# A new operation order at the image boundary, both value tiles ahead of q and k, with moved buffers and two banks for the row maxima

**Trace summary.** The page is one execution under the profiler, slowest core; times in us unless marked ns, Lnnn a source line. Parts: engine busy times, 40 slices in busy tenths (PEclk is TensorE's granted clock), DMA queues, the critical chain, the costliest instruction groups (busy, mean ns, idle before and its releaser), DMA issues.

```text
span 6231.1 us, 91139 instructions
## 1 busy us (share of the span) xinstructions
PE 4863.4 (78%) x30180; PEld 3035.4 (49%) x30180; DVE 4701.6 (75%) x8351; ACT 4546.7 (73%) x6907; POOL 401.7 (6%) x133
## 2 busy tenths in 40 slices
PE   4343778886888868887888868887888868885888
PEld 2000345653556435653656535563556535562566
DVE  3676689976899678976889769886898769984443
ACT  3886579956998479956999479976899569983223
POOL 3000300011000300011000300002000200000000
PEclk7555789987999879997999879997899979997999
DMA  1001200012000110012000120012000120011000
GB/s 62 7 9 38 75 9 18 12 53 67 16 16 35 60 39 16 14 55 67 14 16 12 57 63 18 16 54 68 9 18 14 51 69 14 18 36 37 9 11 9
DMA packets 104798, 199.90 MB, mean 32 GB/s; under 512 B 36632, under 2 KB 41656, under 8 KB 100184
## 3 DMA queue, kind: packets, MB, share of 16 engines
q1 hardware_dynamic: 104280, 193.56, 10.1%
HBM read 110.61 MB, written 82.05 MB: 31 GB/s over the span
## 4 chain that ended last, share of the span: by engine, by line
DVE 30%; issue 23%; PE 18%; ACT 18%; POOL 5%; DMA 3%; SPq 1%; DVEq 0%; ACTq 0%; POOLq 0%
ACT work L923 11%; DVE MX L1482 9%; PE PS L527 6%; DVE M L1333 5%; DVE arena L1411 5%; PE PS L493 4%; ACT work L941 3%; DVE work L1325 3%; POOL RN L2012 3%; DVE work L1293 3%; DVE work L1317 2%; ACT work L948 2%; PE PS L465 2%; PE PS L436 1%; ACT arena L913 1%
## 5 line engine op out<-in xcount | busy, mean ns | idle before, releaser
L923 ACT ACTIVATE work<-arena,T 128x1024 bf16<-128x1024 f32 x1792 | 2039.6, 1140 | 90.8 <-DVE T L1280 61.5
L527 PEld LDWEIGHTS PS<-V,work 128*128 128x128 f32 x16384 | 2016.7, 195 | 119.7 <-ACT work L948 29.2
L527 PE MATMUL PS<-V,work 128*128 128x129 f32 x16384 | 2046.0, 279 | 22.4 <-ACT work L948 22.4
L1482 DVE TENSOR_REDUCE MX<-PS 128x1 f32<-128x512 f32 x2048 | 1408.2, 688 | 548.7 <-PE PS L493 539.4
L948 ACT ACTIVATE work<-PS 128x1024 f32<-128x1024 f32 x1024 | 1039.6, 1015 | 414.8 <-PE PS L511 414.7
L493 PE MATMUL PS<-KP,QP 96*128 96x512 bf16 x2048 | 853.1, 417 | 464.4 <-DVE MX L1482 435.0
L1411 DVE SCALAR_TENSOR_TENSOR arena<-PS,work 128x1024 f32<-128x1024 f32 x512 | 625.0, 1221 | 192.8 <-ACT work L941 192.8
L493 PEld LDWEIGHTS PS<-KP,QP 96*128 96x128 bf16 x2048 | 201.0, 98 | 1037.6 <-DVE MX L1482 960.7
L511 PE MATMUL PS<-QP,KP 99*128 99x512 bf16 x2048 | 621.8, 385 | 70.8 <-ACT work L948 39.1
L913 ACT ACTIVATE arena<-PS 128x1024 f32<-128x1024 f32 x512 | 520.9, 1017 | 162.8 <-PE PS L436 161.7
L1333 DVE MAX8 M<-work 128x8 f32<-128x1024 f32 x512 | 625.6, 1222 | 3.0
(11 more groups left out here) (180 smaller groups left out, 3968.3 us busy)
## 6 DMA issues: line engine op xcount, KB each, us to landing
scr<-work SPq DMA_DIRECT2D x96, 256.0 KB
work<-scr SPq DMA_DIRECT2D x128, 192.0 KB, 2.7
work<-in_x SPq DMA_DIRECT2D x16, 1024.0 KB, 5.2
arena<-in_x SPq DMA_DIRECT2D x8, 2048.0 KB, 11.0
scrX<-arena SPq DMA_DIRECT2D x8, 2048.0 KB, 14.2
XR<-scrX SPq DMA_DIRECT2D x64, 256.0 KB, 2.7
out<-YO SPq DMA_DIRECT2D x64, 256.0 KB, 2.1
scrL<-work SPq DMA_DIRECT2D x24, 512.0 KB, 15.0
```

What stands on the lines that cost most here:

```text
L527: last = mm(PS[:, 5 + i // 2, 136 * (i % 2):136 * (i % 2) + 129], P1[:, (16 * j + k) % 3, t, 128 * i:128 * i + 128], V1[:, mt, :], start=( ...
L923: A(JKA[:, m % 2, :], scores(h, i), ACT.Sign, scale=-1.0, bias=T[:, h % 2, i:i + 1], accum_out=CA[:, h % 2, i:i + 1]).then_inc(s["ca"], 1)
L1482: V.reduce_max(MX[:, c % 2, i, w:w + 1], PS[:, 4, :], AX.X).then_inc(s["mr"], 1)
```

**Starting point.**

| what | value |
|---|---|
| time, median of 3 runs | 6230.21 us (6226.1 to 6232.63) |
| the profiled execution's own time | 6232.92 us |
| its span | 6231.1 us |
| granted TensorE clock, mean | 0.885 |
| TensorE (PE) busy | 4863.4 us, 78% |
| VectorE (DVE) busy | 4701.6 us, 75% |
| ScalarE (ACT) busy | 4546.7 us, 73% |
| GpSimd (POOL) busy | 401.7 us, 6% |
| chain of waits, by engine | DVE 30%, issue 23%, PE 18%, ACT 18%, POOL 5%, DMA 3% |

**Computes.**

```python
# layer 0, on the four 32 x 32 wavelet bands ll, lh, hl, hh of x
q, k, v = conv1x1(ll, qkv_w) in 8 heads of 16; q, k = l2norm(q), l2norm(k)
attn = clip(q @ k.T * 16**-0.5, -32, 32)            # 1024 x 1024 per head
attn = softmax(where(attn in the top 512 of its row, attn, -1e9))
ll_out = group_norm(conv1x1(attn @ v, proj_w))
y = silu(group_norm(depthwise3x3(high)));  high_out = high + alpha * group_norm(conv1x1(y, pw_w))
out = x + 0.1 * iwt(ll + ll_out, high_out)
out = out + 0.1 * group_norm(conv1x1(gelu(group_norm(conv1x1(out, w1))), w2))
# layer 1, on 4096 pixels
q, k, v = Wq x + bq, Wk x + bk, Wv x + bv            # q and k have 16 channels
x = gamma * (Wo softmax(q @ k.T / 4) v + bo) + x
```

**Patch.** Buffers: `JA` (the exponentials of the first attention) moves from places 0 and 1 of `work` to two new places 12 and 13; `OC` and `OB` (the stored heads and their sums, read back) move from `work` to units 5 and 6 of `arena`. Loads: the first half of the next image is loaded once `dls` has passed, in the iteration of head 7, and no longer after all masks; the read-back of the first seven heads waits for `xg`. GpSimd waits for all threshold counts before it writes `DW`, and `LL` waits for the scores of head 6 and no longer for the read-back. Drain: the last five weighings of head 7 stand among the second attention's work. Maxima: the products of chunk 0 alternate between banks 4 and 6, and each waits for the reduction before the last. Order: inside `between` all four engines take their steps in a new order; both value tiles precede q and k, and the square norms precede `ffn1`.

```diff
--- before.py
+++ after.py
@@ -129,7 +129,7 @@
         identb = sb("identb", [128, 128], bf16)
         mhalf = sb("mhalf", [128, 128])
         arena = sb("arena", [128, 2 * NT, N0])
-        work = sb("work", [128, 12, N0])
+        work = sb("work", [128, 14, N0])
         diag = sb("diag", [128, 9 * NPE, 128])
         QP1 = sb("QP1", [128, N1], bf16)
         KP1 = sb("KP1", [128, N1], bf16)
@@ -194,7 +194,7 @@
         def places(a, n):
             return shelf[:, a * N0:(a + n) * N0]
 
-        JA, JD = work[:, 0:2, :], work[:, 2:4, :]
+        JA, JD = work[:, 12:14, :], work[:, 2:4, :]
         JKA = places(4, 1).bitcast(bf16).rearrange("p (a n) -> p a n", a=2)
         JKD = places(5, 1).bitcast(bf16).rearrange("p (a n) -> p a n", a=2)
         P1 = places(6, 3).rearrange("p (j t n) -> p j t n", j=3, t=2)
@@ -210,7 +210,7 @@
         w_v, w_oT = arena[:, 0, 0:128], arena[:, 0, 128:256]
         XQ, DL, GA = units(0, 4), arena[:, 4:7, :], units(7, 1)
         DL0, X1 = units(4, 1), units(12, 4)
-        OC, OB = places(11, 1), places(9, 1)
+        OC, OB = units(5, 1), units(6, 1)
         HF = units(4, 8).rearrange("p (o n) -> p o n", o=2)
         F2 = HF[:, 1, :]
         Q1 = units(8, 1)
@@ -220,6 +220,9 @@
 
         def bank2(k):
             return PS[:, 2 * k:2 * k + 2, :].rearrange("p a n -> p (a n)")
+
+        def maxbank(c, k):
+            return 6 if c == 0 and k % 2 else 4
 
         def scores(h, i):
             return arena[:, (h % 2) * NT + i, :]
@@ -326,6 +329,10 @@
                 for h in range(-1, NH + 1):
                     if l0 and h == NH - 1:
                         load_parts(b)
+                        if more:
+                            sp.wait_ge(s["dls"], (b + 1) * 48)
+                            sp.sem_inc(s["free"], 1)
+                            load_x(b + 1, 0)
                     if head(h):
                         sp.wait_ge(s["tpt"], b * NH + h + 1)
                         for p in range(3):
@@ -345,11 +352,9 @@
                         sp.wait_ge(s["st"], (b * NH + h + 1) * NT)
                         load_head(h + 3)
                     if l0 and h == NH - 1:
+                        sp.wait_ge(s["xg"], (b + 1) * 4)
+                        sp.sem_inc(s["free"], 1)
                         load_done(b, True)
-                        if more:
-                            sp.wait_ge(s["p"], (b + 1) * (NH * NT))
-                            sp.sem_inc(s["free"], 1)
-                            load_x(b + 1, 0)
                     if chunk(h):
                         store(a, h)
 
@@ -481,7 +486,9 @@
                 def maxima(c, k):
                     if not chunk(c):
                         return
-                    pe.wait_ge(s["mr"], a * 256 + c * 32 + k + 1)
+                    pe.wait_ge(s["mr"], a * 256 + c * 32 + k + (0 if c == 0 and k else 1))
+                    if c == 0 and k == 1 and l0:
+                        pe.wait_ge(s["de"], (b + 1) * 6)
                     if k == 0 and c == 0:
                         pe.wait_ge(s["qp1"], b * 192)
                         pe.wait_ge(s["v1c"], b * 8)
@@ -490,7 +497,7 @@
                     elif k == 0 and c == 1:
                         pe.wait_ge(s["mpt"], a * NCH + 2)
                     i, w = divmod(k, 8)
-                    mm(PS[:, 4, :], QP1[0:KS, c * 512 + 128 * i:c * 512 + 128 * i + 128], KP1[0:KS, 512 * w:512 * w + 512],
+                    mm(PS[:, maxbank(c, k), :], QP1[0:KS, c * 512 + 128 * i:c * 512 + 128 * i + 128], KP1[0:KS, 512 * w:512 * w + 512],
                        start=True, stop=True).then_inc(s["m"], 1)
 
                 def maxrow(c):
@@ -543,6 +550,10 @@
                         score(0, i)
                     for k in range(32):
                         maxima(0, k)
+
+                def last_weigh(h, i):
+                    if h == NH:
+                        weigh(h - 1, i)
 
                 def search(h):
                     maxima(h, 1)
@@ -613,18 +624,22 @@
                     l1_weigh(h - 1, 11)
                     maxima(h, 27)
                     score_t(h - 1, 5)
+                    last_weigh(h, 3)
                     l1_score(h - 1, 13)
                     maxima(h, 28)
                     l1_weigh(h - 1, 12)
                     maxima(h, 29)
                     score_t(h - 1, 6)
+                    last_weigh(h, 4)
                     l1_score(h - 1, 14)
                     maxima(h, 30)
                     l1_weigh(h - 1, 13)
                     maxima(h, 31)
                     score_t(h - 1, 7)
+                    last_weigh(h, 5)
                     l1_score(h - 1, 15)
                     l1_weigh(h - 1, 14)
+                    last_weigh(h, 6)
 
                 for h in range(-1, NH + 1):
                     if h == 0:
@@ -632,18 +647,21 @@
                     elif h >= 1:
                         search(h)
                     maxrow(h)
+                    last_weigh(h, 7)
                     l1_weigh(h - 1, 15)
-                    weigh(h - 1, 3)
-                    weigh(h - 1, 4)
-                    weigh(h - 1, 5)
+                    for i in range(3, 6):
+                        if h < NH:
+                            weigh(h - 1, i)
                     score(h + 1, 0)
                     l1_turn(h - 1)
                     l1_score(h, 0)
-                    weigh(h - 1, 6)
+                    if h < NH:
+                        weigh(h - 1, 6)
                     if h >= 0:
                         maxima(h + 1, 0)
                     score(h + 1, 1)
-                    weigh(h - 1, 7)
+                    if h < NH:
+                        weigh(h - 1, 7)
 
 
             def between(f, n, fin, opn):
@@ -728,7 +746,7 @@
                     g, h = divmod(i, 2)
                     if i == 0:
                         pe.wait_ge(s["ll"], n + 1)
-                        pe.wait_ge(s["vt"], n * 2 + 1)
+                        pe.wait_ge(s["vt"], n * 2 + 2)
                     else:
                         pe.wait_ge(s["sq"], n * 4 + i)
                     mm(PS[:, 4, :], w_qkv[:, 128 * g:128 * g + 128], LL[:, 512 * h:512 * h + 512], start=True, stop=True)\
@@ -754,7 +772,7 @@
                         if fin:
                             pe.wait_ge(s["y1"], f * NCH + 2)
                     else:
-                        pe.wait_ge(s["qn"], n * 4 + 4)
+                        pe.wait_ge(s["vt"], n * 2 + 1)
                     for m in range(4):
                         mt = 4 * h + m
                         last = mm(PS[:, 4, m * 128:m * 128 + 128], LL[:, mt * 128:mt * 128 + 128], w_qkv[:, 256:384],
@@ -802,17 +820,21 @@
                                   start=(k == 0), stop=(k == 2))
                     last.then_inc(s["pw"], 1)
 
+                conv(0, 0, 0)
+                values0(0)
+                conv(0, 0, 1)
+                values0(1)
+                qk0(0)
                 proj(0)
                 proj(1)
+                qk0(1)
                 group(0)
-                values0(0)
+                qk0(2)
                 ungroup(0)
-                conv(0, 0, 0)
-                qk0(0)
-                conv(0, 0, 1)
-                qk0(1)
+                qk0(3)
                 conv(0, 0, 2)
-                qk0(2)
+                squares()
+                conv(0, 1, 0)
                 ffn1(0)
                 ffn1(1)
                 ffn1(2)
@@ -826,46 +848,42 @@
                 ffn1(10)
                 ffn1(11)
                 ffn1(12)
-                qk0(3)
                 ffn1(13)
                 ffn1(14)
                 ffn1(15)
-                squares()
+                conv(0, 1, 1)
                 group(3)
-                conv(0, 1, 0)
+                conv(0, 1, 2)
                 ungroup(3)
-                conv(0, 1, 1)
-                conv(0, 1, 2)
+                spread(0)
+                spread(1)
                 ffn2(0)
                 ffn2(1)
                 ffn2(2)
+                group(1)
+                spread(2)
                 ffn2(3)
+                ungroup(1)
                 ffn2(4)
+                spread(3)
                 ffn2(5)
-                group(1)
                 ffn2(6)
-                ungroup(1)
-                spread(0)
-                spread(1)
                 ffn2(7)
-                spread(2)
                 points(0, 0)
-                spread(3)
                 points(0, 1)
                 group(4)
-                values0(1)
                 points(1, 0)
                 ungroup(4)
                 points(1, 1)
                 points(2, 0)
                 values1(0)
                 points(2, 1)
+                values1(1)
                 qk1()
                 group(2)
-                values1(1)
                 values1(2)
+                values1(3)
                 ungroup(2)
-                values1(3)
                 values1(4)
                 values1(5)
                 values1(6)
```

(137 more changed lines are left out.)

**Estimate beforehand.** The prediction took chains between engines, not one full engine, as the bound. Opening slots 84 us, last slot 22, inner boundaries 49 and first boundary 5 sum to 160 us: 6230 - 160 = 6070 us, range 6025 to 6120 us.

**Outcome.** New time over old: 0.9776, so faster.

The changed kernel takes 6090.41 us (median of 4 runs, 6084.73 to 6096.94), against 6230.99 us before on the same chip: 140.6 us less, a ratio of 0.9776 with a 95% interval of 0.9759 to 0.9793. It is faster, and inside the predicted range.

What follows compares the result with a forecast made beforehand.

Steps and rivals of the forecast that it cites:

- Seven opening slots, 12 us each: Chunk 0 row maxima: two banks save 0.70 us on about 17 exposed reductions, 12 us per slot, 84 us in seven.
- It would all count: End of opening slot: the 12 us saved is less than ScalarE's 18.08 us wait for transposed maxima, so none is lost.
- The last opening slot: Last slot, with no heads: all 32 chunk 0 reductions are exposed, giving 22 us.
- Each inner boundary 10 us shorter: Between images: early wavelet and filled TensorE idle time give 10 us per boundary; minus 3 us, 7 x 7 = 49 us.
- the projection would not move: Boundary: the projection still waits for the stored head, so its start stays and only what comes after can shrink.
- ScalarE's 8.54 us of idle time before gelu: Boundary, after the projection: this ScalarE wait was named as time that can shrink, part of the 10 us.
- Minus 3 us per image for wavelet passes: Last slot: GpSimd's earlier wavelet passes hold up VectorE, taking 3 us off each boundary's 10 us gain.
- The first boundary 5 us shorter: First image's boundary: a gain of perhaps 5 us.
- The other side: Boundaries: earlier GpSimd passes hold VectorE and new order adds waits, some 25 us each, giving 6250 us; slower 0.03.

**Why the time came out as predicted, and where the prediction missed.**

The main cause of the gain is the second PSUM bank for the row maxima of chunk 0. With that part alone the kernel took 6128.57 us against 6231.19 us, 102.6 of the 140.6 us. The other 38 us come from the earlier load and the new order of the boundary together.

Three names are used below. The opening slot is the first iteration of `slots`, in which the 32 maxima of chunk 0 are taken. The drain is the last one, which ends with the reciprocal of the last head's sums. The boundary reaches from there to ScalarE's first eviction of the next image's scores.

**Seven opening slots, 12 us each, forecast by "about 17 reductions times 0.70 us of VectorE idle time".** Right: 64.6 us became 52.7 us, 11.8 us each, and 52.5 us with the two banks alone. Reductions that started 1.40 us apart now come every 0.70 us. One bank made a round trip (product 0.61 us, reduction 0.69 us, about 0.10 us between them), and two banks put two items into it. The Trainium skill, page "PSUM — Partial Sum Buffer", section "Summary: rules for kernel authors", says to aim a matmul at another bank than the one being read and to guard by bank. The new kernel does this, and in this trace it is worth 0.70 us per reduction.

**It would all count, because ScalarE waited 18.08 us at the end of the slot.** Right: that wait is 7.63 us now, 10.5 us less, and did not reach zero.

**The last opening slot, which has no heads: 22 us for all 32 reductions.** Right: with the boundary before it, it took 124.9 us instead of 146.4 us, 21.5 us less; with the two banks alone it took 123.6 us.

**Each inner boundary 10 us shorter.** The size was right (115.9 to 105.5 us), the mechanism only in part, so the size is partly luck. The forecast held that the projection would not move. It moved back by 3.3 us, to 12.6 us after the drain's end, since convolution and values are queued ahead of it. Two VectorE operations of the norm behind it, of 2.26 and 2.05 us beside GpSimd's passes, now take 0.16 us each; the forecast had named the second. It also counted on ScalarE's 8.54 us of idle time before gelu. That wait only fell to 6.74 us, while a new wait of 9.59 us stands before the feed-forward. In the image in question gelu starts 53.1 us after the drain's end instead of 56.4 us, silu 71.4 instead of 76.1 us, the pointwise products 76.4 instead of 81.6 us, and the first score eviction comes after 106.6 instead of 114.5 us (each from the start of the last head's reciprocal, at 2729.9 and 2774.5 us). So 3.3 us are gained before gelu, 2.0 us from there to the pointwise products, and 2.6 us behind their start, where spreads and values no longer stand between them. This last reading is argued from the order of the steps; no run moved these steps alone. GpSimd's 21.76 us power for the square norms now starts 26.8 us after the drain's end instead of 52.0 us.

**The forecast took buffers and order as one.** With the old order, the moved buffers, the early load and the new drain changed nothing clear of the noise; the new order with a late load cost 57.6 us; both together gained 38.2 us beside the banks. All four kernels have the two banks:

| | wavelet late | wavelet early |
|---|---|---|
| old boundary order | 6128.57 us | 6133.04 us |
| new boundary order | 6186.14 us | 6090.41 us |

(The kernel at the top left also has the old buffers and the old drain; the other three have the new ones.) With the early wavelet and the old order, 3.8 us per boundary are gained and 3.9 us lost in the slots of each image. With the new order and a late wavelet, VectorE and TensorE stand about 16 us at the first convolution steps, with the projection queued behind them. Only with both is TensorE's hole before the projection filled; it was 9.78 us before the change, and 9.41 us with the early wavelet and the old order.

**Minus 3 us per image for wavelet passes that hold up VectorE.** Right in size (533.7 us became 536.6 us, 3.0 us), and incomplete in cause. With the old order kept, the slots got 3.9 us longer than with the banks alone. One image's timeline gives 2.6 us to VectorE operations with two SBUF inputs that took 2.5 to 2.6 us instead of 1.2 us, and 1.4 us to the last head's weighings, which now stand before the second attention's last product. The forecast did not name the second, and no run undid it by itself. On the first, the Trainium skill, page "SBUF — State Buffer", section "SBUF: two separate sides", says that of a VectorE instruction with two SBUF inputs and a GpSimd instruction that reads SBUF, the one that starts first holds the shared pair of ports for its whole length, and the other waits. For the wavelet passes the trace agrees: an operation with two SBUF inputs started at 2712.34 us and ended at 2714.98 us, 1.08 us after the GpSimd pass ended at 2713.90 us, and masks with one input in PSUM kept their 1.2 us. For GpSimd's power it does not: operations with two SBUF inputs took 1.27 us in the middle of it.

**The first boundary 5 us shorter.** Wrong: it got 14.4 us longer (first eviction at 130.9 us instead of 116.5 us). This is the step that failed. The forecast was a gain of 160 us; the stretches of the two traces give 145.0 us. The first boundary alone is 19.4 us of difference (5 forecast as gain, 14.4 lost), and the other stretches together gave 4.4 us more than forecast. The forecast carried the inner boundaries' gain over to a boundary without feed-forward work. There the order puts the square norms behind values and convolution, 7.7 us later, and puts the normalisation of q ahead of the last taps in VectorE's queue: VectorE idles 14.81 us before it, until GpSimd's power of the square norms (21.77 us) and its copy are done, while in an inner boundary the feed-forward's statistics stand there. With the old order in the first boundary alone the first eviction came at 115.5 us.

**The other side, GpSimd's passes eating both gains for 6250 us.** It did not happen: in the kernel after, two or three operations per image were held up, 0.6 to 2.0 us each, and only those with two SBUF inputs.

**What to carry to other kernels.**

Where two engines hand one buffer back and forth and both show idle time about as long as their work, the loop is bound by its round trip; a second buffer halved the period here, and the gain is counted from the items that have nothing else beside them, checked against the wait that ends the stretch. An earlier load and a new queue order can each be worth nothing, or harm, and only pay together: a step moved to the head of an in-order queue needs its input there first, since everything queued behind it waits too. One order written for all iterations should be costed for the first one as well, where the work that fills its waits is missing.

**What the runs showed of the hardware.**

Beside GpSimd's power of the square norms, which took 21.76 us on 128x128 values, VectorE's convolution taps with two SBUF inputs were not held up, though the taps beside GpSimd's next copy were (two in 4.59 us). Timeline of the kernel after:

```profile
2756.67 21.76 POOL L2029 TENSOR_TENSOR RN<-SSM,mhalf 128x128 f32<-128x128 f32 x1 [8.16 <-DVE SSM L1773]
...
2762.77 1.27 DVE L1806 SCALAR_TENSOR_TENSOR work<-PAD,w_dw,work 128x1024 f32<-128x1024 f32 x1
...
2777.96 4.59 DVE L1806 SCALAR_TENSOR_TENSOR work<-PAD,w_dw,work 128x1024 f32<-128x1024 f32 x2
...
2779.59 1.88 POOL L2035 COPY work<-RN 128x2048 f32<-128x2048 f32 x1
```

The same boundary in the same order differed by 4.8 us between two traces that show no other difference there than the granted clock. In the last paired boundary, which stands outside the loop, with the full change and then with the old order in the first boundary alone (columns: stretch, length, busy time of PE, PEld, DVE, ACT and POOL, granted clock, DMA share, GB/s):

```profile
4831.00:4851.00 20.00, 18.68 (x66) 10.17 (x65) 15.08 (x21) 6.96 (x11) 11.17 (x2) 0.91 0.00 0
```

```profile
4820.00:4840.00 20.00, 18.68 (x53) 10.22 (x53) 10.84 (x16) 3.73 (x6) 7.67 (x2) 0.66 0.00 0
```

At the same TensorE busy time one ran at a mean of 0.91 and the other at 0.66, a mix of the 2.4 and 1.2 GHz levels; six convolution products of that stretch took 2.74 us in the first and 4.81 us in the second, and the boundaries took 101.6 and 106.4 us. In the loop the clock was at the lower level (0.50) from 2731.20 to 2736.00 us in the kernel after: TensorE had stood 2.49 us (shown as issue) before its first convolution, which then took 5.22 us. Outside the loop there was no such gap, and it took 2.74 us. A boundary should therefore be judged by the mean of all its repeats.
